# A four-layer decoder kernel on one core: stages entered on the high parts, a reordered self-attention loop, expert weights as the stationary operand

## What was changed

1. High parts first. Where a stage begins, the products with the high part of x run before those with its low part, each after its own semaphore. The first attention unit starts on the first half of the tokens alone; the second half's transposes come behind its first projections, in other PSUM banks.
2. Self-attention. The swap product and its copies are gone: ScalarE and VectorE copy the values straight from PSUM to both partition halves. The causal products use 64 rows, alternating halves. The loop over `av2` alternates the two column halves of the array, and the order of the loop's parts changes: output projection of the tile before ahead of the wait for the evicted probabilities, `self_out` of this tile at the end.
3. Expert blocks. The rows are scaled by their rstd before the transposes. Gate and up take the weights as the stationary operand and the transposed rows as the moving one, so their result is already transposed for the down product; `act_transposes` and its copy are gone. GpSimd sends a block's results three blocks late instead of two.

The diff, cut to its core:

```diff
             load("x0", x_res[:, 0:4, :], xv[:, 0:4, :])
-            load("x1", x_res[:, 4:8, :], xv[:, 4:8, :])
             load("ident", ident[:, :], a["c_ident"])
             load("wq0", wq_raw[:, 0:1024], a["wq0"][:, 0:1024])
             load("wk0", wk_raw[:, 0:512], a["wk0"][:, 0:512])
+            load("x1", x_res[:, 4:8, :], xv[:, 4:8, :])
...
-            x_transposes(0)
+            x_transposes(0, (0,), Y)
...
                 for k in range(KC):
-                    split_mm(bank[:, 0:256], xT_h[:, k, P * t:P * (t + 1)], xT_l[:, k, P * t:P * (t + 1)],
-                             wq_h[v][:, k, :], wq_l[v][:, k, :], k == 0, k == KC - 1)
+                    split_high(bank[:, 0:256], k, xT_h[:, k, P * t:P * (t + 1)], wq_h[v][:, k, :], wq_l[v][:, k, :])
+                for k in range(KC):
+                    if step_is(u, 0):
+                        pe.wait_ge(S["xT_low"], k + 1)
+                    pe.matmul(bank[:, 0:256], xT_l[:, k, P * t:P * (t + 1)], wq_h[v][:, k, :], start=False,
+                              stop=k == KC - 1, skip_group_check=True)
...
                     project_qk(u3, 1, R[0])
                     vo_product(n, 1)
+                    if step_is(n, -3):
+                        x_transposes(0, (1,), Y)
...
                 if u2.there():
+                    project_t(u2, 1, B[3])
                     if step_is(n, -2):
-                        x_transposes(2, (1,))
-                        pe.wait_ge(S["xT_low"], 12)
-                    project_t(u2, 1, B[3])
+                        x_transposes(2, (1,), Y)
...
                 for r in range(4):
-                    pe.matmul(Y[r][:, 0:DM], ident_b[:, :], causal[:, :].unsqueeze(1).broadcast_to([P, 4, SQ]),
+                    d = slice(64 * (r % 2), 64 * (r % 2 + 1))
+                    pe.matmul(Y[r][:, 0:DM], ident_b[d, :], causal[d, :].unsqueeze(1).broadcast_to([64, 4, SQ]),
                               start=True, stop=False, skip_group_check=True)
...
-            for g in range(4):
-                pe.wait_ge(S["v2"], g + 1)
-                pe.matmul(R[g][:, :], swap[:, :], v_sb[:, 2 * g:2 * g + 2, :].rearrange("p t n -> p (t n)"),
-                          start=True, stop=True).then_inc(S["v2_mm"], 1)
...
                 if t == 7:
                     ranks(1)
-                if t >= 2:
-                    x1_transposes(t - 2)
+                    route(5)
                 if t >= 1:
-                    self_out(t - 1)
+                    self_proj(t - 1)
                 if t == 5:
                     ranks(0)
                 pe.wait_ge(S["pt2"], t + 1)
-                for b in range(2):
-                    for g in range(8):
+                for g in range(8):
+                    for b in range(2):
...
                 if t + 2 < NT:
                     self_scores(t + 2)
+                if t == 7:
+                    ranks(2)
                 if t >= 1:
-                    self_proj(t - 1)
+                    x1_transposes(t - 1)
+                self_out(t)
...
             def row_transposes(i):
-                pe.wait_ge(ld_xg[i % 4], 16 * (i // 4 + 1))
+                pe.wait_ge(S["xg_scaled"], i + 1)
...
-                for k in range(KC):
-                    ins = pe.matmul(bank[:, :], xgT[i % 4][:, P * k:P * (k + 1)], w[:, :, m, k, :],
-                                    start=k == 0, stop=k == KC - 1)
+                for ic in range(IC):
+                    for k in range(KC):
+                        ins = pe.matmul(bank[:, P * ic:P * (ic + 1)], w[:, ic, m, k, :], xgT[i % 4][:, P * k:P * (k + 1)],
+                                        start=k == 0, stop=k == KC - 1)
                 ins.then_inc(S["gu_mm"], 1)
-            def act_transposes(i):
...
-                for ic in range(IC):
-                    ins = pe.transpose(R[1][:, P * ic:P * (ic + 1)], prod_buf[:, i % 2, P * ic:P * (ic + 1)], ident[:, :])
-                ins.then_inc(S["at_mm"], 1)
...
-                    ins = pe.matmul(R[2 + i % 2][:, 0:DM], actT[:, i % 2, P * ic:P * (ic + 1)], w[:, ic, :],
+                    ins = pe.matmul(R[2 + i % 2][:, 0:DM], prod_buf[:, i % 2, P * ic:P * (ic + 1)], w[:, ic, :],
                                     start=ic == 0, stop=ic == IC - 1)
...
             for g in range(4):
                 act.wait_ge(S["v2_mm"], g + 1)
-                copy(v_sb[:, 2 * g:2 * g + 2, :].rearrange("p t n -> p (t n)"), R[g][:, :]).then_inc(S["v2"], 1)
+                copy(vexp[0:64, 4 * g:4 * g + 4:2, :, 0:AD], v_parts(R[g])[0:64, :, :, 0, :])
+                copy(vexp[64:128, 4 * g:4 * g + 4:2, :, AD:2 * AD], v_parts(R[g])[0:64, :, :, 1, :]).then_inc(S["vs_a"], 1)
...
+            def row_scaled(i):
+                act.wait_ge(S["xg_rstd"], i + 1)
+                copy(xg[i % 4][:, 0:DM], xg[i % 4][:, 0:DM], row_rstd[:, i % 4:i % 4 + 1]).then_inc(S["xg_scaled"], 1)
...
+                if i + 1 < BLOCKS:
+                    row_scaled(i + 1)
+                silu(i)
+                if i + 2 < BLOCKS:
+                    row_square(i + 2)
...
             for i in range(BLOCKS):
                 row_scale(i)
                 row_results(i)
-                if i >= 2:
-                    send(i - 2)
+                if i >= 3:
+                    send(i - 3)
+            send(BLOCKS - 3)
```

More of the change, by code:

```diff
@@ L429, in split_mm, with split_high @@
                 return pe.matmul(out, ll, rh, start=False, stop=stop, skip_group_check=True)
+            def split_high(out, k, lh, rh, rl):
+                pe.matmul(out, lh, rh, start=k == 0, stop=False, skip_group_check=True)
+                pe.matmul(out, lh, rl, start=False, stop=False, skip_group_check=True)
             def x_transposes(norm, halves=(0, 1), banks=R):
@@ L545, in step0 @@
                         pe.wait_ge(L0["sub"], u1.count(1, 1))
+                    if step_is(n, -2):
+                        pe.wait_ge(S["xT_low"], 4)
+                        pe.wait_ge(S["ctx_low"], 2)
                     project_qk(u3, 0, R[0])
@@ L582, in step0 @@
                     project_qk(u3, 2, R[2])
-                    vo_product(n, 2)
+                    if not step_is(n, -3):
+                        vo_product(n, 2)
                 if um.there():
@@ L590, in step0 @@
                     project_qk(u3, 3, R[3])
-            pe.wait_ge(S["xT_low"], 2)
+                    if step_is(n, -3):
+                        pe.wait_ge(S["xT_low"], 4)
+                        vo_product(n, 2)
+            pe.wait_ge(S["xT_high"], 2)
             pe.wait_ge(S["ctx_low"], 1)
@@ L617, in _ @@
                 if t % 4 == 0:
-                    pe.wait_ge(S["xT_low"], 4 + 2 * (t // 4) + 2)
+                    for k in range(KC):
+                        pe.wait_ge(S["xT_high"], 4 + 2 * (t // 4) + k + 1)
+                        for d in (t, t + 2):
+                            split_high(y_tile(d), k, xT_h[:, k, P * d:P * (d + 1)], wf_h[:, k, :], wf_l[:, k, :])
+                elif t % 4 != 2:
+                    for k in range(KC):
+                        split_high(y_tile(t), k, xT_h[:, k, P * t:P * (t + 1)], wf_h[:, k, :], wf_l[:, k, :])
                 for k in range(KC):
-                    ins = split_mm(y_tile(t), xT_h[:, k, P * t:P * (t + 1)], xT_l[:, k, P * t:P * (t + 1)],
-                                   wf_h[:, k, :], wf_l[:, k, :], k == 0, k == KC - 1)
+                    if t % 4 == 0:
+                        pe.wait_ge(S["xT_low"], 4 + 2 * (t // 4) + k + 1)
+                    ins = pe.matmul(y_tile(t), xT_l[:, k, P * t:P * (t + 1)], wf_h[:, k, :], start=False,
+                                    stop=k == KC - 1, skip_group_check=True)
                 ins.then_inc(S["ffn_mm"], 1)
@@ L645, in project_t @@
                 for k in range(KC):
-                    ins = split_mm(bank[:, :], wq_h[0][:, k, P * hh:P * (hh + 1)], wq_l[0][:, k, P * hh:P * (hh + 1)],
-                                   xT_half(xT_h, k, u.half()), xT_half(xT_l, k, u.half()), k == 0, k == KC - 1)
+                    pe.matmul(bank[:, :], wq_h[0][:, k, P * hh:P * (hh + 1)], xT_half(xT_h, k, u.half()),
+                              start=k == 0, stop=False, skip_group_check=True)
+                    pe.matmul(bank[:, :], wq_l[0][:, k, P * hh:P * (hh + 1)], xT_half(xT_h, k, u.half()),
+                              start=False, stop=False, skip_group_check=True)
+                for k in range(KC):
+                    if step_is(u, 0) or step_is(u, 1):
+                        pe.wait_ge(S["xT_low"], 8 + 2 * u.half() + k + 1)
+                    ins = pe.matmul(bank[:, :], wq_h[0][:, k, P * hh:P * (hh + 1)], xT_half(xT_l, k, u.half()),
+                                    start=False, stop=k == KC - 1, skip_group_check=True)
                 ins.then_inc(L1["proj"], 1)
@@ L663, in step1 @@
                 if u2.there():
+                    if step_is(n, -2) or step_is(n, -1):
+                        pe.wait_ge(S["xT_high"], 8 + 2 * u2.half() + 2)
```

(112 more changed lines are left out.)

51 lines of the change are left out of this document (17 added, 34 removed).

## The program it belongs to

```python
x = x + tanh(g_xattn[0]) * L0_xattn(layernorm(x), ctx)   # 16 heads of 128, rmsnorm on q and k, softmax, Wo
x = x + tanh(g_ffn[0])   * L0_ffn(layernorm(x))          # x @ W * scale, then a norm with tanh
x = x + tanh(g_xattn[1]) * L1_xattn(layernorm(x), ctx)   # 16 heads, 8 kv heads, mask, softmax, Wo
x = x + tanh(g_ffn[1])   * L1_ffn(layernorm(x))

def L1_ffn(x):                                           # 16 heads of 16
    xn = rmsnorm(x, w_ln1)
    attn = softmax(where(causal, q @ k.T * 16 ** -0.5, -inf))
    x = x + (attn @ v) @ Wo.T
    xn = rmsnorm(x, w_ln2)
    top2, idx = top_k(xn @ Wr.T, 2); p = softmax(top2)   # 8 experts
    y = Wd[e] @ (silu(Wg[e] @ xn) * (Wu[e] @ xn))        # 256 -> 512 -> 256, for every expert e
    return x + sum over the two chosen of p * y
```

## The kernel as it stood

| | |
|---|---|
| median of 3 runs | 670.0 us (668.82 to 672.41) |
| the profiled execution | 665.28 us, span 663.5 us |
| busy: TensorE / its weight loads / VectorE / ScalarE / GpSimd | 88% / 73% / 54% / 49% / 39% |
| chain that ended last, by engine | TensorE 70%, VectorE 13%, GpSimd 6%, ScalarE 5%, issue 3%, DMA 3% |

### Profiler output for the unedited kernel

One profiled execution on the slowest core, in us unless ns is written; L12 is line 12 of the kernel. 1 busy time (PEld: TensorE's weight loads), 2 busy tenths in 40 slices (PEclk: granted clock), 3 DMA queues, 4 the chain that ended last, 5 costly groups with the idle time before them and its releaser, 6 DMA issues.

```text
span 663.5 us, 12918 instructions
## 1 busy us (share of the span) xinstructions
PE 585.1 (88%) x5046; PEld 482.6 (73%) x5046; DVE 359.8 (54%) x759; ACT 324.4 (49%) x686; POOL 261.1 (39%) x362
## 2 busy tenths in 40 slices
PE   1798999999999988798999996888983999999990
PEld 0687999999998876687888885767771566666660
DVE  5457767767767668454555455555663333222224
ACT  2588877878877346454444432254441322333310
POOL 3354555555544222125222224800066344444430
PEclk9999999999999989999999999799995999999995
DMA  8999100000300004000000000011045489988925
GB/s 325 351 309 315 66 2 1 1 2 1 144 1 1 2 1 159 1 2 1 1 0 0 0 1 1 1 58 40 2 136 215 150 307 325 321 318 314 313 84 198
DMA packets 30053, 74.20 MB, mean 112 GB/s; under 512 B 3408, under 2 KB 20176, under 8 KB 26288
## 3 DMA queue, kind: packets, MB, share of 16 engines
q1 hardware_dynamic: 26800, 67.29, 29.9%
q0 software_dynamic: 1872, 5.13, 2.0%
q10 hardware_dynamic: 1328, 1.05, 0.5%
HBM read 56.72 MB, written 16.74 MB: 111 GB/s over the span
## 4 chain that ended last, share of the span: by engine, by line
PE 70%; DVE 13%; POOL 6%; ACT 5%; issue 3%; DMA 3%; SPq 0%; POOLq 0%; DVEq 0%; ACTq 0%
PE banks L871 12%; PE bank L427 6%; PE bank L891 5%; PE bank L461 5%; PE bank L429 5%; PE bank L428 5%; PE banks L427 5%; PE banks L428 4%; PE banks L429 4%; POOL rnorm L1661 3%; PE bank L497 3%; PE bank L659 2%; PE bank L832 2%; DVE norm_buf L1314 2%; DVE sumsq L1310 2%
## 5 line engine op out<-in xcount | busy, mean ns | idle before, releaser
L1637 POOL TENSOR_TENSOR probs<-probs,srec 128x512 f32<-128x512 f32 x32 | 33.4, 1043 | 102.2 <-DVE srec L1403 72.4
L1314 DVE TENSOR_TENSOR norm_buf<-norm_buf,rnorm 128x512 f32<-128x512 f32 x64 | 42.7, 688 | 48.7 <-POOL rnorm L1661 48.7
L1283 DVE TENSOR_TENSOR act_r<-bank,act_r 128x512 fp32r<-128x512 f32 x64 | 41.0, 683 | 43.5 <-ACT act_r L919 43.4
L427 PE MATMUL banks<-w_r,act_r 128*128 128x256 f32 x192 | 58.5, 305 | 3.8 <-POOL w_r L1643 3.4
L1661 POOL TENSOR_TENSOR rnorm<-sumsq_eps,neg_half 128x4 f32<-128x4 f32 (+1 forms) x48 | 58.8, 1224 | 3.8
L1176 ACT ACTIVATE ctxT<-banks,row_rstd 128x512 f32<-128x512 f32 x23 | 15.8, 687 | 83.4 <-PE banks L871 83.4
L919 ACT ACTIVATE qT<-bank 128x512 f32<-128x512 f32 (+1 forms) x41 | 23.1, 563 | 65.1 <-PE bank L429 64.6
L428 PE MATMUL banks<-w_r,act_r 128*128 128x256 f32 x192 | 54.1, 282 | 0.0
L429 PE MATMUL banks<-w_r,act_r 128*128 128x256 f32 x192 | 54.0, 281 | 0.0
L919 ACT ACTIVATE norm_buf<-bank 128x512 f32<-128x512 f32 x64 | 38.4, 599 | 28.3 <-PE bank L429 28.3
L1778 POOL DMA_INDIRECT results<-kT,send_to x23 | 25.4, 1104 | 67.0 <-issue 46.7
(11 more groups left out here) (291 smaller groups left out, 1669.1 us busy)
## 6 DMA issues: line engine op xcount, KB each, us to landing
reg_c<-in_gu SPq DMA_DIRECT2D x12, 1024.0 KB, 5.4
rows<-reg_e SPq DMA_DIRECT2D x1, 10320.0 KB, 40.2
reg_c<-in_dn SPq DMA_DIRECT2D x12, 512.0 KB, 6.6
reg_d<-in_gu SPq DMA_DIRECT2D x6, 1024.0 KB, 5.7
reg_e<-in_gu SPq DMA_DIRECT2D x5, 1024.0 KB, 5.8
reg_c<-in_wo SPq DMA_DIRECT2D x2, 2048.0 KB, 12.1
reg_d<-in_dn SPq DMA_DIRECT2D x6, 512.0 KB, 7.0
reg_d<-rows SPq DMA_DIRECT2D x23, 129.0 KB, 2.8
```

The costliest lines, as they stand in the source:

```text
L427: pe.matmul(out, lh, rh, start=start, stop=False, skip_group_check=True)
L1283: dve.tensor_tensor(ac_l[:, :, t:t + 4, half].rearrange("p h t q -> p t h q"), bank[:, :].rearrange("p (t h q) -> p t h q", t=4, h=2), f(a ...
L1314: dve.tensor_tensor(raw[:, j, :, :], raw[:, j, :, :], rnorm[:, j, :].unsqueeze(2).broadcast_to([P, 4, HD]), ALU.mult).then_inc(L0["scaled" ...
```

## On the chip

New time over old: 0.9567, so faster.

| | before | after |
|---|---|---|
| median | 670.8 us (668.82 to 672.41, 4 runs) | 641.3 us (640.06 to 642.18, 4 runs) |
| the profiled execution / its span | 665.28 / 663.5 us | 642.05 / 640.3 us |
| ratio, with its 95% interval | | 0.9567 [0.9532, 0.9602] |

The kernel is 29.5 us faster, 4.3%. The two traces differ by 23.2 us only: the profiled execution of before, 665.28 us, was shorter than every timed run of its kernel.

The account below looks back on a forecast made before the run. TensorE was taken to bound the kernel almost everywhere the change acts. Savings, in us, of 7 - 2.8 + 1 + 9 + 4 + 3 + 2.6 + 3 = 27, less 1 for hand-overs, led to 644 us, range 636 to 655.

Parts of the forecast that it names:

- The self-attention loop: In the self-attention loop, a turn of 6.57 us shortens by 1.3 to 1.5 us, an estimated 9 us over the loop.
- alternation: In the loop's weighted values, alternating halves of the array cuts 58 ns an instruction towards 34, saving 0.75 us a turn.
- the order: At the end of a loop turn, the output projection covers the wait for the two evictions, saving 0.6 us.
- The causal products on 64 rows: In the self-attention loop, the changed causal products save 0.15 us a turn.
- The swap: In self-attention, the swap product (3.65 us) and its copies go, saving 4 us.
- The expert blocks: In the expert part, blocks take about 5.5 us instead of 5.82; 22 blocks give back 7 us.
- The strongest way to the other side: Gate and up weight loads stay exposed at 58 ns each, adding 43 us, 687 us total; slower by over 0.5%: 0.04.
- The first block's rows: At the first expert block, waiting for square, power and scaling of its rows costs an estimated 2.8 us.
- What the last block saves: At the last expert block, a transpose and a copy fall away, saving 1 us.
- The start: At the kernel's start, the first projection no longer waits for the second half's transposes, an estimated 3 us.
- The other entries: At later stage entries, starting on high parts saves 1.3 us twice; moving the second half behind first projections saves 3 more.

## Review

### Why the prediction was right, and which of its terms were not

The prediction was 644 us, with 636 to 655; measured were 641.3 us, and 29.5 us gained where 26 to 27 were forecast. The main cause is as it was told: TensorE is on the chain nearly everywhere (70% of the span before), and the change takes work and waits from it, with self-attention the largest part: from its first product to its last value products the stage went from 71.6 to 58.9 us. Each part put alone into the kernel before shows it: self-attention alone gained 15.5 us, the stage entries alone 13.0, the expert part alone 4.1. The three add up to 32.6, 3 more than the whole change gained.

- **The self-attention loop** (forecast: 1.3 to 1.5 us a turn, 9 in all) was right by turn. A steady turn went from 6.57 to 5.25 us. With the value products in the old order, one column half after the other, it took 5.97 us; with the old order of the loop but alternating products 5.73. So alternation is worth 0.72 us a turn (forecast 0.75) and the order 0.48 (forecast 0.6). The causal products on 64 rows take 0.32 us instead of 0.53 (forecast 0.15 less); the three overlap by about 0.1. The forecast split a turn into 5.5 us of work and 1 of waiting; the trace of before has 5.83 of work and 0.74 of waiting. The products went from 58 to 35 ns an instruction, as the score products of cross-attention, which alternate halves already, had promised (34 ns). The Trainium skill, page "TensorE: Matmul & The Clock Gate", Part 3, says that matmuls on different tiles of the array run at the same time; the trace agrees, with 1.85 us down to 1.13. Over the loop the two traces differ by 7.3 us, not 9: in after's trace a stretch at a granted clock of 0.67 (434 to 438 us) fell into the first turn, which took 5.78 us where before took 5.21 and the kernel with the self-attention part alone 4.49. Behind the loop the two traces lose 0.7 us, which the forecast didn't have: the last tile's value products ended at 470.7 us, but their normalisation on VectorE came at 472.0, behind the routing of an earlier tile, and the output projection behind it ran at half the clock, 2.08 us instead of 1.03. In all three traces with the new order this stretch at half the clock begins within 4 us of the start of the last value products; in the five with the old order it begins 8 us or more behind it, when the routing's products are all but done. With the old order put back into the kernel after, TensorE was through the routing 8.1 us after the start of the last value products, against 10.1; the scatter's sends, one each 1.27 us on GpSimd, kept that from showing in the time.
- **The swap** (forecast 4 us) was right: the product of 3.65 us and the copy behind it, 440.09 to 444.29 before, went to 0.2. The stretch from the stage's first product to the first value products gained 5.4 us; most of the rest is clock: before's first six products of the stage took 0.43 us each and later ones 0.23.
- **The expert blocks** (forecast: 5.5 us each instead of 5.82, 7 less 2.8 plus 1, so 5.2 net) were right by block, 5.52 us, and a bit too high in the sum. The 32 weight loads a block hide fully: gate and up take 3.57 us, 112 ns an instruction, just what products of that shape had shown elsewhere in the kernel before (3.57 us for 32). The strongest way to the other side, loads that cost 58 ns each and 687 us in all, didn't happen. The first block's rows took 2.0 us longer to their gate product, where 2.8 had been estimated. From the first gate product to the last down product the kernel gained 6.1 us and the end lost 0.8, which makes 5.3 where 8 were forecast. What the last block saves, 1.2 us from its up product to its down product, came as forecast; the blocks before it gave 4.9 instead of 6.6. One of them took 6.6 us: its rows landed 5.89 us after their issue, and have to be squared and scaled ahead of the transposes now, which cost TensorE 1 us; the first blocks lost another 0.5, as their stretch at half the clock reached 4.5 us past the start of the first gate product (to 496.8) and before's 3.5 (to 513.7). The 0.8 at the end is the read of the results, 4.90 us to landing instead of 4.05, which the change doesn't touch. With the expert part alone the kernel was 4.1 us faster, with an interval from 2.4 to 6.4.
- **The start** (forecast 3 us) gave 1.9. TensorE began its first projection 2.7 us earlier, 16.17 us instead of 18.84, but x's second half, loaded behind the first weights, landed at 13.66 us, and the chain then ran through its statistics and normalisation on VectorE, which also does the low parts.
- **The other entries** (forecast 1.3 twice for the high parts, 3 for the second half moved back) gave 2.2 in the FFN, 1.9 in self-attention and 1.8 in the second attention, 5.9 in all against 5.6. The clock moved between them: before lost 1.7 us in the FFN to a stretch at half the clock, 240.6 to 244.0 us, which after doesn't have; after lost 1.4 in the second attention to one from 268.1 to 271.5, which before doesn't have. Without these the FFN gained 0.5 and the second attention 3.2, the 3 of the forecast. All four traces of kernels without the new entries have the first stretch, all four with them the second.
- **What was left out: the clock.** The sum used one trace of before, whose execution took 665.3 us, and took its result from the median, 670. The terms sum to 23.2 us when read from the two traces; the medians differ by 29.5. A second trace of before, of an execution of 671.9 us, is 6.7 us longer than the first, and the largest part of the excess, 3.0 us, lies where TensorE had waited: after 1.18 us of waiting ahead of the first value products it worked at about half the clock (0.59 and 0.55 granted) and the turn took 8.23 us instead of 5.21. The ten runs of before, unchanged, spread from 665.8 to 672.9 us, with a granted clock of 0.972 in the shortest and 0.962 in the longest; the kernel after spreads over 2 us. With the stage entries alone, four runs of five had 0.975 and took 657.2 to 657.6 us, 8.4 us below the shortest of before and 13 below its median. So about 5 of the 29.5 us have to do with stretches at half the clock: before's median is 5.5 us above its first trace, after's 0.8 below its own. It isn't that after is free of them: by an estimate from the three traces that counts half of TensorE's busy time in such stretches as lost, before's short execution lost 6.3 us, the longer one 12.7 and after's 8.3. That before has more of them because TensorE waits more there is argued; the stretch in the FFN, gone with the wait of 2.22 us in front of it, is the one place where the traces show it. Which entry keeps the clock up in the four short runs isn't settled: the one profile of that kernel fell on its longest run. That the parts alone overlap in these stretches would explain the 3 us by which they exceed the whole; it is argued, not shown. The Trainium skill, page "TensorE: Matmul & The Clock Gate", Part 1, puts it as "the default state is throttled, and activity releases the throttle"; the traces agree, with 3.10 us for value products that took 1.85 at the full clock.

That the time came so close was in part luck, as two things weighed against each other: the sum of 26 was 3 us above what the two traces differ by, and the medians differ by 6 more than the traces do.

### What to carry to other kernels

Read a term of the sum from one turn of the steady loop, by products of the same shape elsewhere in the trace: both loop terms (1.32 us a turn, 0.30 us a block) came out within 0.2 us. Then ask for each saving at a stage's edge what is next behind it: a later load, an engine in its order, a queue of sends; there the terms were off by 1 to 2 us each. And where TensorE waits about 1 us at a stage's edge, a second execution may show a half-clock stretch behind it that the first one doesn't; compare the profiled execution's own time with the median before taking a sum from it.

### What the runs showed of the hardware

- Float32 products of 128x128 by 128 columns, each instruction with its own weight load, ran at 112 ns an instruction, 3.57 us for 32, in the steady blocks. The same columns in instructions of 512, a quarter of the loads, took 3.44 us for 8, 108 ns for each 128 columns: the loads (199 ns each in the record) cost at most 4 ns each.
- A wait of about 1.18 us was followed by full clock in one execution of the same kernel (value products of 1.85 us) and by half in another (3.10 us). Waits of 0.74 us in every turn let the clock be in most turns, but a turn at half the clock followed one of them in the kernel with the stage entries alone, and cost 1.6 us.
- Two value products of 34 columns on the two column halves of the array take 35 ns an instruction when they alternate and 58 when they don't.
- The granted clock of the first 24 us reads 1.00 in both traces, but fp32r products of 256 columns took 0.21 us each there and 0.12 later in the same kernel: there the length of a product says more than that column.
